# A fused attention and recurrence kernel: both directions of a pair of chunks in one instruction of 1024 columns

## What was changed

The tiles of the two directions become one tile of 1024 columns each. Both halves now lie in the order of the columns in memory, the three running tiles o, p and q have 514 columns per direction, and the scans, still one per direction, read and write the backward half reversed. All other steps of a pair are one instruction for both directions, over a two-part access where the data are not contiguous (k, v, the image and the kept y); the PSUM banks 4 and 5, and 6 and 7, are read as one tile. The semaphores count pairs. The projection of k for both chunks comes first and then that of v, each pair of matmuls behind the evacuation of the one before. The one-column carries are copied for both directions at once. The split of x takes two chunks in one instruction. The output convolution uses the banks in another order, (i + 2) % 4.

The diff, cut to its core; in the last part, VectorE's recurrence, the lines taken out are those of the kernel above and are left out here too.

```diff
@@ -110,7 +111,7 @@
 STATS_SLOT = [3, 6, 12, 16]
 LOAD_SLOT = [0, 1, 5, 8, 14, 18, 48, 51]
 KEEP_SLOT = 22
-SPLIT_SLOT = [45, 46, 48, 49, 51, 52, 54, 55]
+SPLIT_SLOT = [45, 48, 51, 54]
 ORDER = [c for j in range(HALF) for c in (j, NCH - 1 - j)]
 
 
@@ -225,20 +226,14 @@
             setup[:, o:o + n] for o, n in ((0, 3 * C), (3 * C, C), (4 * C, C), (5 * C, C), (6 * C, 3 * TAPS)))
         dw_rows = kv[:, 0, 0:TAPS * 3 * C]
         kvr_bias = sb("kvr_bias", [C, 4])
-        o_run = [sb(f"o_run{d}", [C, CHUNK + 1]) for d in range(2)]
-        p_run = [sb(f"p_run{d}", [C, CHUNK + 1]) for d in range(2)]
-        q_run = [sb(f"q_run{d}", [C, CHUNK + 1]) for d in range(2)]
-        dk = [sb(f"dk{d}", [C, CHUNK]) for d in range(2)]
-        bx = [sb(f"bx{d}", [C, CHUNK]) for d in range(2)]
-        ax = [sb(f"ax{d}", [C, CHUNK]) for d in range(2)]
-        ex = [sb(f"ex{d}", [C, CHUNK]) for d in range(2)]
-        rden = [sb(f"rden{d}", [C, CHUNK]) for d in range(2)]
-        y_kept = [sb(f"y_kept{d}", [C, HALF, CHUNK]) for d in range(2)]
-        gate = [sb(f"gate{d}", [C, CHUNK]) for d in range(2)]
-        hbuf = [sb(f"hbuf{d}", [C, CHUNK]) for d in range(2)]
-        sq = [sb(f"sq{d}", [C, CHUNK]) for d in range(2)]
-
-        bank = [ctx.enter_context(nc.psum_tensor(f"bank{i}", [128, 512], F32)) for i in range(8)]
+        o_run, p_run, q_run = (sb(f"{n}_run", [C, 2 * RUN]) for n in "opq")
+        dk, bx, ax, ex, rden, gate, hbuf, sq = (
+            sb(n, [C, 2 * CHUNK]) for n in ("dk", "bx", "ax", "ex", "rden", "gate", "hbuf", "sq"))
+        y_kept = sb("y_kept", [C, NCH, CHUNK])
+
+        banks = [ctx.enter_context(nc.psum_tensor(f"banks{i}", [128, 2 * 512], F32)) for i in range(4)]
+        bank = [banks[i // 2][:, i % 2 * 512:(i % 2 + 1) * 512] for i in range(8)]
+        PROJ, OUT = banks[2][0:C, :], banks[3][0:C, :]
         QBANK = [bank[0], bank[1], bank[3]]
         GRAM, SMALL = bank[2], bank[3]
         ABANK = [bank[2], bank[3]]
...
+        def two(t, first, second):
+
+            end = second + (1 if second > first else -1)
+            return t[:, first:(end if end >= 0 else None):second - first, :]
+
+        def places(b, j):
+            return [(chunk_of(j, d) + HALF * b.parity) % NCH for d in range(2)]
+
+        def kpair(b, which, j):
+            return two(kv[:, which, :].rearrange("p (c n) -> p c n", n=CHUNK), *places(b, j))
+
+        def kslice(b, which, j, d):
+            o = places(b, j)[d] * CHUNK
+            v = kv[:, which, o:o + CHUNK]
             return v[:, ::-1] if d else v
+
+        def xpair(b, j):
+            return two(xs[:].rearrange("p (c n) -> p c n", n=CHUNK), *[b.parity * NCH + chunk_of(j, d) for d in range(2)])
+
+        def ypair(j):
+            return two(y_kept[:], j, NCH - 1 - j)
+
+        def halves(t):
+            return t.rearrange("p (d n) -> p d n", d=2)
+
+        def direction(t, d):
+
+            v = t[:, d * CHUNK:(d + 1) * CHUNK]
+            return v[:, ::-1] if d else v
+
+        def before_t(run):
+
+            return halves(run[:])[:, :, 0:CHUNK]
+
+        def after_t(run, d):
+
+            return run[:, CHUNK + 1:2 * CHUNK + 1][:, ::-1] if d else run[:, 1:CHUNK + 1]
+
+        def starts(run):
+            return run[:, 0:2 * CHUNK + 2:2 * CHUNK + 1]
+
+        def start(run, d):
+            o = d * (2 * CHUNK + 1)
+            return run[:, o:o + 1]
+
+        def ends(run):
+            return run[:, CHUNK:CHUNK + 2]
 
         def rows(img, chunk, shift=0):
 
...
@@ -521,16 +555,14 @@
 
             def project_kv(b, n):
 
-                chunk, which = ORDER[n // 2], n % 2
+                j, which, d = n // 4, n % 4 // 2, n % 2
                 if n == 0:
                     pe.wait_ge(kvr_ready, 2 * b + 1)
-                if n < 2 and before(b):
-                    pe.wait_ge(ln_var, NCH * b - 3 + n)
-                if n >= 2:
-                    pe.wait_ge(kv_evac, 2 * NCH * b + n - 1)
-                if n in (4, 5) and before(b):
-                    pe.wait_ge(ln_var, NCH * b - 5 + n)
-                pe.matmul(bank[4 + n % 2][0:C, :], kvr_scaled[:, which * C:(which + 1) * C], xslot(b, chunk),
+                if which or j:
+                    pe.wait_ge(kv_evac, NCH * b + n // 2)
+                if which == 0 and j < 2 and before(b):
+                    pe.wait_ge(ln_var, HALF * b - 1 + j)
+                pe.matmul(bank[4 + d][0:C, :], kvr_scaled[:, which * C:(which + 1) * C], xslot(b, chunk_of(j, d)),
                           start=True, stop=True).then_inc(kv_proj, 1)
 
             def accumulate(dst, terms, done, half=None):
...
@@ -603,14 +635,14 @@
                     if i == 0:
                         pe.wait_ge(a_split, b + 1)
                         pe.wait_ge(a_put, 80 * (b + 1))
-                    if i < 2:
-                        pe.wait_ge(v_split, NV * b + vn(NCH - 2 + i) + 1)
+                    if 2 <= i < 4:
+                        pe.wait_ge(v_split, NV * b + vn(NCH - 4 + i) + 1)
                     elif i >= 4:
                         pe.wait_ge(x1_ready, NCH * b + i - 3)
                     last = v_batch(min(NCH - 1, i + 1)) if i + 1 >= TAPPED else UNITS // 2 - 1
                     for n in (last - 1, last):
                         pe.wait_ge(v_put[n % 2], v_puts(b, n))
-                accumulate(bank[i % 4][0:C, :], [(w, im) for im, w in terms_of(
+                accumulate(bank[(i + 2) % 4][0:C, :], [(w, im) for im, w in terms_of(
                     lambda t: rows(v_a, i, SHIFTS[t]), lambda t: rows(v_b, i, SHIFTS[t]), lambda t: rows(v_c, i, SHIFTS[t]),
                     lambda t: a_a[:, t, :], lambda t: a_b[:, t, :], lambda y: a_c[:, y, :])], conv2, half)
 
...
+                                  start=True, stop=True).then_inc(var_done, 1)
                 j = at(slot, times, "centre", HALF)
                 if j is not None:
+                    pe.wait_ge(h_ready, lnu(b, j) + 1)
+                    if j > HALF or before(b):
+                        pe.wait_ge(fin, lnu(b, j))
                     for d in range(2):
-                        n = lnu(b, j, d)
-                        pe.wait_ge(h_ready, n + 1)
-                        if j > HALF or before(b):
-                            pe.wait_ge(fin, n - 1)
-                        pe.matmul(bank[6 + d][0:C, :], center, hbuf[d][:], start=True, stop=True).then_inc(hc_done, 1)
+                        pe.matmul(bank[6 + d][0:C, :], center, hbuf[:, d * CHUNK:(d + 1) * CHUNK],
+                                  start=True, stop=True).then_inc(hc_done, 1)
                 j = at(slot, times, "r", HALF)
                 if j is not None:
+                    if j == HALF:
+                        pe.wait_ge(kvr_ready, 2 * b + 2)
+                        pe.wait_ge(kv_evac, NCH * (b + 1))
+                    else:
+                        pe.wait_ge(ln_var, lnu(b, j))
+                    if j == PAIRS - 1 and nxt is not None:
+                        pe.wait_ge(kv_evac, NCH * nxt + 2)
                     for d in range(2):
-                        n = lnu(b, j, d)
-                        if j == HALF:
-                            pe.wait_ge(kvr_ready, 2 * b + 2)
-                            pe.wait_ge(kv_evac, 2 * NCH * (b + 1))
-                        else:
-                            pe.wait_ge(ln_var, n - 1)
-                        if j == PAIRS - 1 and nxt is not None:
-                            pe.wait_ge(kv_evac, 2 * NCH * nxt + 3 + d)
                         pe.matmul(bank[4 + d][0:C, :], kvr_scaled[:, QK:QK + C], xslot(b, chunk_of(j, d)),
                                   start=True, stop=True).then_inc(r_proj, 1)
 
...
-            def split_x(b, i):
-
-                if i == 0:
+            def split_x(b, k):
+
+                if k == 0:
                     act.wait_ge(G[0]["b"], b + 1)
                     if before(b):
                         act.wait_ge(v_conv, len(DENSE) * b)
                         act.wait_ge(a_ps, b.n)
-                if i >= 2:
-                    act.wait_ge(x_split, NCH * b + i - 1)
-                elif before(b):
-                    act.wait_ge(x_split, NCH * b)
+                if k or before(b):
+                    act.wait_ge(x_split, X_BATCHES * b + k)
                 if before(b):
-                    n = NCH // STREAM + i // STREAM
+                    n = NCH // STREAM + k
                     act.wait_ge(st_in[n % 2], st_value(b, n))
                 s, bias = gn[0][:, 6:7], gn[0][:, 7:8]
-                act.activation(xn[:, i % 2, :], xin(b, i), ACT.Identity, bias=bias, scale=s).then_inc(xn_ready, 1)
-                act.activation(rows(x_a[0:C], i), asrows(xin(b, i)), ACT.Identity, bias=bias,
-                               scale=s).then_inc(x_hi_ready, 1)
-
-            def evacuate_kv(b, n):
-                if n == 0:
+                act.activation(xn_m2[:], xin(b, 2 * k, 2), ACT.Identity, bias=bias, scale=s).then_inc(xn_ready, 1)
```

(194 more changed lines are left out.)

143 lines of the change are left out of this document (29 added, 114 removed).

## What the kernel has to compute

```python
def reference(x, ...):
    x = x + _L0_conv_ref(_gn(x), ...)   # convolutional channel attention
    x = x + _L1_conv_ref(_gn(x), ...)   # bidirectional WKV recurrence
    return x

# of _L0 only outf reaches the output:
qkv = dwconv3x3(conv1x1(x, w_qkv), w_qkv_dw); q, k, v = split(qkv)
attn = softmax(einsum('bhds,bhes->bhde', l2norm(q), l2norm(k)) * temperature)
out = conv1x1(einsum('bhde,bhes->bhds', attn, v), w_proj)
vf = second half of dwconv3x3(conv1x1(out, w_kv), w_kv_dw)
outf = conv1x1(einsum('bhde,bhes->bhds', attn, vf), w_projf)

# _L1, xs = tokens (4096 per image), k, v, r = xs @ Wk, Wv, Wr; forward and backward over time:
def step(carry, kv_t):
    p, q, o = carry
    no = jnp.maximum(o, u + kt)
    A = jnp.exp(o - no); Bw = jnp.exp(u + kt - no)
    y = (A * p + Bw * vt) / (A * q + Bw)
    no2 = jnp.maximum(w + o, kt)
    A2 = jnp.exp(w + o - no2); B2 = jnp.exp(kt - no2)
    return ((A2 * p + B2 * vt, A2 * q + B2, no2), y)
h = jax.nn.sigmoid(r) * 0.5 * (x_fwd + x_bwd)
h = (h - mu) * jax.lax.rsqrt(var + LN_EPS) * ln_g + ln_b
out = h @ Wo
```

## Baseline

| what | value |
|---|---|
| median of 3 runs (lowest to highest) | 1978.6 us (1975.48 to 1981.08) |
| the profiled execution, its span | 1977.89 us, 1975.7 us |
| TensorE (PE) busy | 1588.3 us, 80% |
| VectorE (DVE) busy | 1545.3 us, 78%, 2799 instructions |
| ScalarE (ACT) busy | 1091.4 us, 55%, 1906 instructions |
| mean granted TensorE clock | 0.912 |
| 300 to 1700 us, of each 200 us | PE 171.28 to 176.85, DVE 163.46 to 174.70, ACT 113.36 to 124.74 us busy |
| 1700 to 1850 us | PE 89.06, DVE 116.24, ACT 82.55 us busy |
| 1850 to 1976 us | PE 48.79, DVE 92.02, ACT 69.73 us busy |
| chain that ended last | PE 37%, issue 32%, DVE 17%, ACT 12% |

### Its profile

One profiled execution on the slowest core, in us unless ns is written; L12 is line 12 of the kernel. 1 busy time (PEld: TensorE's weight loads), 2 busy tenths in 40 slices (PEclk: granted clock), 3 DMA queues, 4 the chain that ended last, 5 costly groups with the idle time before them and its releaser, 6 DMA issues.

```text
span 1975.7 us, 28487 instructions
## 1 busy us (share of the span) xinstructions
PE 1588.3 (80%) x9860; PEld 1048.0 (53%) x9860; DVE 1545.3 (78%) x2799; ACT 1091.4 (55%) x1906; POOL 38.5 (2%) x37
## 2 busy tenths in 40 slices
PE   0899988899879988889979988799979988874154
PEld 0785775367635675357734675367634675421011
DVE  5334587988889887978889887988889787986875
ACT  1222364756556654756547664766557654554564
POOL 5000000000000000000000000000000000000000
PEclk9999999899989999899998999899988999876566
DMA  3203111122012021221112120221111020000001
GB/s 83 76 26 89 42 49 34 54 60 58 25 51 72 25 65 31 57 62 40 42 39 68 41 65 23 54 71 36 47 45 46 17 57 23 17 16 16 0 0 32
DMA packets 40866, 86.61 MB, mean 44 GB/s; under 512 B 11824, under 2 KB 18768, under 8 KB 38416
## 3 DMA queue, kind: packets, MB, share of 16 engines
q1 hardware_dynamic: 40720, 84.73, 15.9%
HBM read 36.19 MB, written 12.58 MB: 25 GB/s over the span
## 4 chain that ended last, share of the span: by engine, by line
PE 37%; issue 32%; DVE 17%; ACT 12%; DMA 1%; SPq 1%; POOL 0%; DVEq 0%; ACTq 0%; POOLq 0%
PE bank L541 23%; PE bank L533 4%; PE bank L588 2%; PE bank L639 2%; ACT bx L869 2%; PE bank L645 2%; ACT ax L870 2%; PE bank L653 2%; DVE p_run L1231 2%; ACT ax L874 2%; ACT bx L873 1%; DVE ex L1225 1%; DVE q_run L1216 1%; DVE dk L1266 1%; DVE bx L1221 1%
## 5 line engine op out<-in xcount | busy, mean ns | idle before, releaser
L541 PE MATMUL bank<-wq_a,x_a 128*128 128x192 f16 (+1 forms) x2376 | 423.7, 249 | 53.6 <-DVE cols L1343 30.0
L541 PE MATMUL bank<-wq_b,x_b 128*128 128x192 f16 (+1 forms) x2376 | 423.0, 249 | 0.0
L776 ACT ACTIVATE qkT<-bank,pix_mask 128x192 f32<-128x192 f32 (+1 forms) x264 | 109.3, 417 | 408.7 <-PE bank L541 408.0
L541 PEld LDWEIGHTS bank<-wq_a,x_a 128*128 128x128 f16 (+1 forms) x2376 | 238.9, 101 | 85.1 <-issue 53.3
L541 PEld LDWEIGHTS bank<-wq_b,x_b 128*128 128x128 f16 (+1 forms) x2376 | 236.9, 100 | 35.1 <-issue 34.5
L541 PE MATMUL bank<-v_a,a_a 128*96 128x512 f16 x576 | 227.1, 394 | 13.9 <-DVE low L1132 8.1
L541 PE MATMUL bank<-v_b,a_b 128*96 128x512 f16 x576 | 224.9, 391 | 0.0
L1216 DVE TENSOR_TENSOR_SCAN q_run<-ax,q_run,bx 96x512 f32<-96x512 f32 x128 | 159.3, 1272 | 35.0 <-ACT ax L874 34.2
L653 PE MATMUL bank<-hbuf,par 96*96 96x512 f32 x128 | 84.6, 796 | 123.2 <-DVE hbuf L1174 123.2
L533 PE MATMUL bank<-xs,kvr_scaled 96*96 96x512 f32 x256 | 134.4, 651 | 50.5 <-ACT kv L766 42.3
L1042 DVE SCALAR_TENSOR_TENSOR v_acc<-xn_m,dws,v_acc 96x378 f32<-96x378 f32 (+3 forms) x256 | 139.9, 595 | 25.6 <-ACT v_acc L804 25.6
(11 more groups left out here) (170 smaller groups left out, 2932.7 us busy)
## 6 DMA issues: line engine op xcount, KB each, us to landing
xst<-x SPq DMA_DIRECT2D x56, 384.0 KB, 3.7
xs<-x SPq DMA_DIRECT2D x15, 768.0 KB, 7.5
x_b<-x_a SPq DMA_DIRECT2D x32, 195.0 KB, 2.5
x_c<-low SPq DMA_DIRECT2D x96, 65.0 KB, 2.0
out<-xs SPq DMA_DIRECT2D x8, 768.0 KB, 4.3
out<-xs SPq DMA_DIRECT2D x16, 384.0 KB, 4.0
v_b<-v_a SPq DMA_DIRECT2D x16, 195.0 KB, 2.5
v_c<-low SPq DMA_DIRECT2D x48, 65.0 KB, 2.1
```

Source lines behind the costliest of these rows:

```text
L541: mm = pe.matmul(dst, stationary, moving, start=(i == 0), stop=(i == n - 1))
L776: act.activation(qkT[0:m, i % QRING, :], QBANK[RING_BANK["q", i]][0:m, 0:QK], ACT.Copy, scale=pix_mask[0:m, i:i + 1]).then_inc(qk_evac, 1)
```

## A guess before measuring

VectorE and TensorE share the limit between first and last image; the last 250 us are one recurrence's VectorE, ScalarE, VectorE chain. Terms -20, -8, +12, +12 and +6 us sum to +2 us: 1981 us, range 1955 to 2004.

## Timing with the edit

New time over old: 1.0063, so slower.

The changed kernel takes 1991.9 us (median of six, 1989.6 to 1993.8) against 1979.7 us for the kernel before on the same chip: a ratio of 1.0063, with a 95% interval of 1.0048 to 1.0078. It is 12.2 us slower. The profiled execution took 1992.35 us, its span is 1990.2 us.

A forecast was written before the change was run, and what follows sets the result against it.

The forecast's parts named there:

- forecast of no change: Whole kernel: sum +2 us, no real change, 1981 us; chances: faster 0.39, within 0.3% 0.21, slower 0.40.
- Instructions saved: VectorE: 544 512-column instructions and 168 one-column copies go, some 58 us busy, a third on the path: -20 us.
- The wait for the split of v: TensorE before the output convolution: wait for v's last split goes, 5.6 us in 400 us, part on path: -8 us.
- The scans of q behind the exponentials: First scan no longer hides behind second direction's exponentials, 1.3 us more per pair: +12 us tail, +12 us steady part.
- The projections of k and v: TensorE waits for a 1.2 us evacuation where 0.68 us was enough, some 3 times an image, partly hidden: +6 us.
- elsewhere: Hand-over by halves lost outside the scans of q: 0.2 us more per pair, beside 1.3 us at the scans.

## Looking back

### Why the forecast of no change missed the loss

**The main cause.** The change makes engines wait for both halves of a pair at two places where the waiting engine has nothing else to do. First, TensorE may write the PSUM banks of k and v only when ScalarE has copied both out (the evacuation): with that evacuation alone put back to halves the kernel took 1971.8 us instead of 1991.9, and with it merged in the kernel before, together with the changed order of the projections, it took 1994.3 us instead of 1978.5. Second, the layer norm's chain of hops between VectorE, ScalarE and TensorE: with it alone put back to halves the kernel took 1963.3 us, and with it merged in the kernel before, together with the sigmoid ahead of it, 1995.0 us instead of 1979.0. With both put back the kernel took 1945.6 us, so the two cost 46.3 us together, and all the rest of the change gained 33.4 us. The measured loss is the difference of the two, about 13 us.

**Instructions saved: the mechanism was right, ScalarE was left out.** The forecast had VectorE's busy time fall by 58 us, 38 us of it by merged instructions and 20 us by fewer one-column copies, and put a third of that on the path, -20 us. The duration was right: 1215 ns for 1024 columns, forecast 1.21 us. But VectorE's busy time fell by 38.8 us only. The copies gave 9 us, not 20: they overlap, so that the kernel before was busy with all three kinds for 29.4 us and not 40. And the forecast took nothing for ScalarE, whose busy time fell by 92.4 us. Everything but the two hand-overs gained 33.4 us, where the forecast's terms for it, these 20 us, 8 us for the wait below and 24 us of loss at the scans, left a gain of 4 us. The Trainium skill, page "VectorE: DVE Perf Modes", section "The TRN2 errata — SBUF-src ops pay a fixed extra latency per instruction", says that a single large tile pays the latency between instructions once, where many small ones pay it each time. The trace agrees: 1040 ns for ScalarE's 1024-column exponential against two of 614 ns, and 1215 ns for VectorE's product against two of 676 ns. Two in a row overlap, though, so the time saved is smaller than these durations say: 0.61 + 0.53 us against 1.04 us on ScalarE, 0.60 + 0.68 us against 1.21 us on VectorE.

**The wait for the split of v: gone, its share not isolated.** The forecast gave -8 us to the removed wait of TensorE before the output convolution, as part of a larger wait. But the whole of it was 8.1 us over the span before; it is no longer in the trace. In its neighbourhood TensorE's wait for VectorE's search of the attention matrices' largest entry grew from 24.0 to 29.6 us, and while TensorE began the output convolution 9.8 us earlier over seven images, VectorE reached the first output sum only 1.9 us earlier. No run removed the wait alone.

**The scans of q behind the exponentials: too large.** This was the forecast's largest loss, +24 us, from the belief that the merged exponential stage takes as long as the ten halves. In the pair read in the tail it takes 5.15 us to the scans instead of 5.89 us, so the second scan ends 7.62 us after the stage's start instead of 7.17 us (5.15 + 2.47 against 5.89 + 1.28): +0.45 us per pair, not +1.5. VectorE's wait there did grow, from 34.2 to 60.2 us, but the kernel with both hand-overs by halves, which took 1945.6 us, still has 63.0 us of it. So the wait cannot explain the loss; what it costs alone stays open. With the exponential stage alone back to halves the kernel was 23.5 us slower than the changed one, not faster, though that run also delays the next pair's difference, so it does not price the hand-over alone.

**The projections of k and v: right, but a third of the size.** The forecast gave +6 us, three longer waits an image and partly hidden. There are five that end with the evacuation, each some 0.45 us longer (3.57 us together in the fourth image before, 5.80 us after), in the part of an image where TensorE does the convolutions for q and k. With the evacuation back by halves that part became 20.0 us shorter over seven images. Alone in the kernel before this cost 15.8 us, taken out of the changed kernel it gave 20.1 us. Part of the cost goes with the clock: in the changed kernel the first and longest of these waits, 1.66 us, was followed by 3.4 us at half clock (1.2 GHz) in four of the last six images, so that the eight matmul records behind it took 5.21 us to the start of the next instead of 3.51 us, 1.70 us lost each time. With the evacuation by halves, a wait of 1.23 us, the clock stayed at 2.4 GHz there in every image. The Trainium skill, page "TensorE: Matmul & The Clock Gate", section "Terms", prices such time as its length times one less the share of pulses that pass. By that rule 3.4 us at half clock cost an estimated 1.7 us, and the trace agrees with 1.70 us. Why a wait of 1.66 us was followed by the drop in four images and not in the other two stays open. With the evacuation merged in the kernel before, the drop came in one image of the six, and the kernel lost 15.8 us all the same.

**The layer norm's hops: missing.** The forecast had no term for them, only 0.2 us "elsewhere". From the gating product to the end of the last pair it took 13.2 us before and 18.4 us after, since each engine starts only when the one ahead has finished both halves. Behind the last image's attention, in the tail where its recurrence runs alone, six pairs pass through this chain, four of the last image and two of the one before. TensorE is at half clock for most of that time, 186.0 of 235.3 us before. The tail of the kernel with this chain alone merged is 15.3 us longer than before. In the changed kernel the tail is only 6.4 us longer, as the merged instructions of the recurrence win time back there: with both hand-overs by halves the tail takes 226.2 us, 9.1 us less than before. Putting this chain back also shortened the pipelined part by 17.4 us, with 23.9 us less time at half clock, while merging it in the kernel before lengthened that part by only 2.3 us. So much of its price in the pipelined part depends on where the clock drops fall; that is read from the sums and not isolated by a run.

**The sum.** The forecast of +2 us for a time of 1981 us put the two hand-overs at 6 us where they cost about 46, and the rest of the change at a gain of 4 us where it gained 33.4. These errors, 40 us one way and 29 the other, partly cancelled, so that the sum came out 10 us low. That 1991.9 us lies inside the stated range of 1955 to 2004 us is in part luck, and with nearly equal chances given to faster and slower (0.39 and 0.40) the forecast had not told the sign. How the 33.4 us divide among VectorE, ScalarE, the removed wait and the scans was not measured.

### What to carry to other kernels

Merge two halves into one instruction where both producer and consumer are the same engine or the consumer has other work; suspect the merge where a second engine waits for the first half and has nothing else to do. Before merging, list for each instruction who waits for it and whether that engine sets the pace of its stage: the saving here was 0.07 to 0.1 us per instruction, and one exposed hand-over cost 0.45 us or more. It is no law: ScalarE's exponentials feed VectorE's waiting scans, and with them by halves again the kernel took 2015.5 us, 23.5 us more than the changed one. A wait that grew need not be the cause of a loss: the kernel of 1945.6 us has 63.0 us of idle time before the scans of q, the kernel before 34.2 us.

### What the runs showed of the hardware that I had not expected

A somewhat longer pause of TensorE can cost more than its length, but need not. At the same place of the last six images the granted clock stayed at 1.00 behind 1.23 us of idle time in each of the four kernels with the evacuation by halves. Behind 1.66 us it fell to one half for 3.4 us in four of six images of the changed kernel, and in one, two and none of six in the kernels that had the merged evacuation alone, the layer norm's chain by halves, and ScalarE's exponentials by halves. The total of half-clock time in the pipelined part went from 160.4 us before to 174.1 us after, and to 136.5 us in the kernel that took 1945.6 us.

ScalarE gained at least as much as VectorE from merging: its 512-column exponential takes 614 ns and the 1024-column one 1040 ns, a saving of 188 ns of duration, against 137 ns for VectorE's product. The durations of the five groups of the exponential stage sum to 429.2 us by halves and 351.7 us merged. Neighbours overlap, so that ScalarE's time with at least one of them running fell by less, from 375.0 to 327.6 us.
